# Softmax denominators of an attention unit: key tiles added by VectorE first, one multiplication by ones afterwards

**Profile.** The page is one execution under the profiler, slowest core; times in us unless marked ns, Lnnn a source line. Parts: engine busy times, 40 slices in busy tenths (PEclk is TensorE's granted clock), DMA queues, the critical chain, the costliest instruction groups (busy, mean ns, idle before and its releaser), DMA issues. The chain is left out here.

```text
span 5837.0 us, 104729 instructions
## 1 busy us (share of the span) xinstructions
PE 5553.7 (95%) x33840; PEld 4610.8 (79%) x33840; DVE 3622.7 (62%) x7040; ACT 2584.5 (44%) x3737; POOL 2906.1 (50%) x2620
## 2 busy tenths in 40 slices
PE   8999979999999999999899999999999999999799
PEld 7888856666666666666699999998999999999686
DVE  5444446665666666555566666666666666666466
ACT  2222223333333333233466666666666666666410
POOL 1111213443444444411377777777777777777404
PEclk9999989999999999999899999999999999999899
DMA  6555454333434333343367667776878667676548
GB/s 213 183 172 172 165 163 118 104 113 105 119 111 127 113 104 108 104 124 113 92 133 153 113 132 176 143 151 131 184 175 217 124 120 176 133 153 112 121 175 285
DMA packets 478110, 836.20 MB, mean 143 GB/s; under 512 B 54273, under 2 KB 159490, under 8 KB 475251
## 3 DMA queue, kind: packets, MB, share of 16 engines
q1 hardware_dynamic: 337011, 541.90, 29.2%
q0 software_dynamic: 140928, 292.13, 27.7%
HBM read 501.55 MB, written 332.30 MB: 143 GB/s over the span
## 5 line engine op out<-in xcount | busy, mean ns | idle before, releaser
L1544 POOL DMA_INDIRECT mid_base<-e_rows,e_ox x556 | 1165.2, 2096 | 367.1 <-POOL e_ox L1539 252.5
L1652 DVE TENSOR_TENSOR e_wgu_lo<-e_wgu,e_wgu_hi 128x2048 fp32r<-128x2048 f32 x278 | 637.4, 2293 | 813.9 <-ACT e_wgu_hi L1576 724.8
L1532 POOL DMA_INDIRECT e_xg<-mid_xn,e_ix x556 | 619.9, 1115 | 338.5 <-POOL e_ix L1529 228.5
L1589 ACT CAST e_xT_hi<-e_ps_t 128x512 fp32r<-128x512 f32 x556 | 298.9, 590 | 947.9 <-PE e_ps_t L1717 942.9
L1730 PE MATMUL e_ps_g<-e_xT_hi,e_wgu_hi 128*128 128x256 f32 x2224 | 653.1, 294 | 12.6 <-issue 12.6
L1730 PE MATMUL e_ps_g<-e_xT_lo,e_wgu_hi 128*128 128x256 f32 x2224 | 630.1, 283 | 0.0
L1730 PE MATMUL e_ps_g<-e_xT_hi,e_wgu_lo 128*128 128x256 f32 x2224 | 629.9, 283 | 0.0
L1730 PE MATMUL e_ps_u<-e_xT_hi,e_wgu_lo 128*128 128x256 f32 x2224 | 629.4, 283 | 0.0
L1730 PE MATMUL e_ps_u<-e_xT_lo,e_wgu_hi 128*128 128x256 f32 x2224 | 629.4, 283 | 0.0
L1730 PE MATMUL e_ps_u<-e_xT_hi,e_wgu_hi 128*128 128x256 f32 x2224 | 629.4, 283 | 0.0
L933 POOL DMA_INDIRECT mid_ids<-b_pairs,b_cell x512 | 516.5, 1009 | 148.9 <-issue 147.5
(11 more groups left out here) (241 smaller groups left out, 13598.3 us busy)
## 6 DMA issues: line engine op xcount, KB each, us to landing
b_q<-mid_q_hi SPq DMA_DIRECT2D x128, 256.0 KB
b_xT_hi<-mid_xT_hi SPq DMA_DIRECT2D x32, 1024.0 KB
b_xT_lo<-mid_xT_lo SPq DMA_DIRECT2D x32, 1024.0 KB
mid_base<-b_x SPq DMA_DIRECT2D x32, 1024.0 KB, 6.8
c_cell<-mid_base SPq DMA_DIRECT2D x128, 256.0 KB, 5.4
e_wgu<-in_gate_w SPq DMA_DIRECT2D x62, 512.0 KB
e_wgu<-in_up_w SPq DMA_DIRECT2D x62, 512.0 KB
e_wd<-in_down_w SPq DMA_DIRECT2D x62, 512.0 KB
```

The costliest lines, as they stand in the source:

```text
L1532: pool.indirect_dma_start(xg[s][:, i, :], None, t["xn"], bass.IndirectOffsetOnAxis(ap=ix[s][:, i:i + 1], axis=0))\
L1544: pool.indirect_dma_start(t[f"base{i}"], bass.IndirectOffsetOnAxis(ap=ox[s][:, i:i + 1], axis=0), rows[s][:, i, :], None, compute_op=ALU.a ...
L1589: act.copy(xT_hi[s][:, i * DC // 2 * RB:(i + 1) * DC // 2 * RB], ps_t[i][:, :]).then_inc(xT_hi_ready, 1)
L1652: dve.tensor_tensor(wgu_lo[s][:, :], wgu[s][:, :], wgu_hi[s][:, :].bitcast(F32), ALU.subtract)\
```

**Starting point.**

- median of 3 executions: 5826.78 us (5825.96 to 5835.94)
- profiled execution: 5838.79 us, span 5837.0 us, mean granted clock 0.982
- busy share of the span: TensorE 95%, VectorE 62%, ScalarE 44%, GpSimd 50%
- 1,800 to 2,000 us (inside the attention stage): TensorE 184.43, VectorE 122.53, ScalarE 68.99, GpSimd 90.85 us busy of 200; granted clock 0.97
- instructions on `ps_d`, multiplications by ones: first at 829.9 us, last at 2829.5 us

**Reference program.**

```python
k = _compress(k, conv_w, conv_b)            # 2048 positions -> 512 keys
v = _compress(v, conv_w, conv_b)
k = jnp.concatenate([null_k, k], axis=1); v = jnp.concatenate([null_v, v], axis=1)
dots = jnp.einsum('bhid,bhjd->bhij', q, k) * d ** (-0.5)
dots = jnp.where(q_idx[:, None] < k_idx[None, :], mask_value, dots)   # the null key is never masked
attn = jax.nn.softmax(dots, axis=-1)
out = jnp.einsum('bhij,bhjd->bhid', attn, v)
...
return x + attention(xn) + ffn(xn)          # x: (4, 2048, 512), 16 heads of 32
```

**Patch.** Of the multiplications by ones, one set of four (one per head) remains per unit. VectorE adds a unit's key tiles into a new tile `p_sum` (`add_past`, in slots 6, 8 and 10; the four heads at once, 2,048 elements per partition), the first addition starting from `p_diag`. TensorE multiplies `p_sum` by ones in slot 0 of the following unit; a unit with no past tile multiplies `p_diag` in its own slot 7. `normalise` moves from slot 0 to 1 and `invert` from slots 1-4 to 2-5. ScalarE now also waits for VectorE's addition before it overwrites `p_diag` or `p_past`. To make room in SBUF for `p_sum`, three scratch tiles go: the row maxima write their by-product over the scores in PSUM instead of into `junk`, the hyperbolic tangent goes straight into `gated`, and `bcmp` shares another tile.

```diff
...
@@ (buffers)
-        junk = [sb(f"junk{r}", [P, NC]) for r in range(2)]
+        p_sum = sb("p_sum", [P, HPC, QC])
-        th = sb("th", [P, TB])
-        bcmp = sb("bcmp", [P, 3, EXPERTS])
+        bcmp = tmp[0][:, 0:3, :]
...
@@ -969,11 +970,16 @@
                     dst = p_diag
                     if u and h == 0:
                         act.wait_ge(pv_done, pv_index(u - 1, (u - 1) % NCH) + 1)
+                        if (u - 1) % NCH:
+                            act.wait_ge(dve_summed, past_index(u - 1, 0) + 1)
+                        else:
+                            act.wait_ge(d_filled, u)
                 else:
                     c = past_index(u, kt)
                     dst = p_past[c % 2]
                     if c >= 2 and h == 0:
                         act.wait_ge(pv_done, pv_of_past[c - 2] + 1)
+                        act.wait_ge(dve_summed, c - 1)
                 act.activation(dst[:, h, :], ps_t[i % 2][:, :], ACT.Exp, scale=SCALE).then_inc(t_emptied, 1)
 
             pv_of_past = [pv_index(u, kt) for u in range(NU) for kt in range(u % NCH)]
@@ -989,8 +995,8 @@
                 n = s * HJ + j
                 act.wait_ge(g_filled, n + 1)
                 if n:
-                    act.wait_ge(g_emptied, n)
-                act.activation(th[:, :], ps_f[0][:, :], ACT.Tanh, scale=0.5).then_inc(tanh_ready, 1)
+                    act.wait_ge(h_ready, n)
+                act.activation(gated[:, :], ps_f[0][:, :], ACT.Tanh, scale=0.5).then_inc(tanh_ready, 1)
 
             def split_h(s, j):
                 act.wait_ge(h_ready, s * HJ + j + 1)
@@ -1059,9 +1065,7 @@
                 if w_ == NC:
                     dve.wait_ge(s_last_ready, u // NCH * HPC + h + 1)
                     floor = s_last[:, h:h + 1]
-                if u or i >= 2:
-                    dve.wait_ge(s_emptied, 16 * u + i - 1)
-                dve.tensor_tensor_reduce(junk[i % 2][:, 0:n], S[:, 0:n], mask[:, 2 + NC - n:2 + NC], 1.0, floor, ALU.add, ALU.max,
+                dve.tensor_tensor_reduce(S[:, 0:n], S[:, 0:n], mask[:, 2 + NC - n:2 + NC], 1.0, floor, ALU.add, ALU.max,
                                          mx[:, qt, h:h + 1]).then_inc(s_emptied, 1)
 
             def negate(u):
@@ -1074,9 +1078,22 @@
                                          nm[:, :, 3 * DH:3 * DH + HPC].bitcast(F32), ALU.mult,
                                          ALU.subtract).then_inc(nm_ready, 1)
 
+            def add_past(u, kt):
+                c = past_index(u, kt)
+                dve.wait_ge(t_emptied, t_index(u, kt, HPC - 1) + 1)
+                if kt == 0:
+                    dve.wait_ge(masked, HPC * (u + 1))
+                    dve.wait_ge(d_filled, u)
+                else:
+                    dve.wait_ge(dve_summed, c)
+                earlier = p_sum if kt else p_diag
+                dve.tensor_tensor(p_sum[:, 0:4, :], earlier[:, 0:4, :], p_past[c % 2][:, 0:4, :], ALU.add)\
+                    .then_inc(dve_summed, 1)
+
             def normalise(u):
                 c = u // NCH % DC
                 dve.wait_ge(pv_done, pv_first(u + 1))
+                dve.wait_ge(d_filled, u + 1)
                 dve.wait_ge(t_emptied, t_null(u) + 1)
                 if u:
                     dve.wait_ge(att_ready, u)
@@ -1092,7 +1109,7 @@
             def gate_out(s, j):
                 n = s * HJ + j
                 dve.wait_ge(tanh_ready, n + 1)
-                dve.scalar_tensor_tensor(gated[:, :], th[:, :], 1.0, ps_f[0][:, :], ALU.add, ALU.mult).then_inc(g_emptied, 1)
+                dve.scalar_tensor_tensor(gated[:, :], gated[:, :], 1.0, ps_f[0][:, :], ALU.add, ALU.mult).then_inc(g_emptied, 1)
 
             def up_out(s, j):
                 n = s * HJ + j
...
@@ -1245,10 +1262,10 @@
                                 split_w(9)
                         if k in (6, 8, 10):
                             down_out(s, (k - 6) // 2)
-                    if k == 0 and u:
+                    if k == 1 and u:
                         normalise(u - 1)
-                    if 1 <= k <= QTC and u:
-                        invert(u - 1, k - 1)
+                    if 2 <= k < QTC + 2 and u:
+                        invert(u - 1, k - 2)
                     if u + 1 < NU:
                         if k < 8:
                             row_max(u + 1, 2 * k)
@@ -1259,6 +1276,8 @@
                         split_w((1, 3, 7, 9, 10).index(k) + 1)
                     if k == 9 and u % NCH == 0 and 2 <= u // NCH + 1 < ITEMS:
                         place_null(u // NCH + 1)
+                    if k in (6, 8, 10) and (k - 6) // 2 < u % NCH:
+                        add_past(u, (k - 6) // 2)
                     g, part = (u - 1) // GU_UNITS, (u - 1) % GU_UNITS
                     if 0 <= g < NG:
                         group(g, part * SLOTS + k)
@@ -1328,12 +1347,23 @@
                     pe.wait_ge(t_emptied, t_index(u, kt, HPC - 1) + 1)
                     src = p_past[past_index(u, kt) % 2]
                 first, stop = kt == n, kt == n - 1 or n == 0
-                for dst in (ps_o, ps_d):
-                    for h in range(HPC):
-                        head = slice(h * DH, (h + 1) * DH)
-                        lhs = vc[g % 2][:, kt, head] if dst is ps_o else ones[:, :]
-                        last = pe.matmul(dst[head, :], lhs, src[:, h, :], start=first, stop=stop)
+                for h in range(HPC):
+                    head = slice(h * DH, (h + 1) * DH)
+                    last = pe.matmul(ps_o[head, :], vc[g % 2][:, kt, head], src[:, h, :], start=first, stop=stop)
                 last.then_inc(pv_done, 1)
+
+            def denominators(u):
+                n = u % NCH
+                if n:
+                    pe.wait_ge(dve_summed, past_index(u, n - 1) + 1)
+                else:
+                    pe.wait_ge(masked, HPC * (u + 1))
+                if u:
+                    pe.wait_ge(od_emptied, u)
+                src = p_sum if n else p_diag
+                for h in range(HPC):
+                    last = pe.matmul(ps_d[h * DH:(h + 1) * DH, :], ones[:, :], src[:, h, :], start=True, stop=True)
+                last.then_inc(d_filled, 1)
 
             def gate_up(s, j, a, part):
                 dst = ps_f[a]
@@ -1399,10 +1429,15 @@
                         scores_t(u, kt, h)
                     for kt in pv_slots(n, k):
                         values(u, kt)
+                    if k == 7 and n == 0:
+                        denominators(u)
+                    if k == 0 and u and (u - 1) % NCH:
+                        denominators(u - 1)
                     if k == 10:
                         if u + 1 < NU:
                             turn_max(u + 1)
                         scores_null(u)
+            denominators(NU - 1)
 
 
 def stage_e(nc, t):
```

More of the change, by code:

```diff
@@ L694, in stage_b @@
         pv_done = sem("pv_done")
+        dve_summed = sem("dve_summed")
+        d_filled = sem("d_filled")
         den_ready = sem("den_ready")
@@ L1204, in _ @@
             do(dve.tensor_scalar(start[:, :], start[:, :], float(RB), None, ALU.mult))
-            do(dve.tensor_tensor(bcmp[:, :, :], incl[:, None, :].broadcast_to([P, 3, EXPERTS]),
+            do(dve.tensor_tensor(bcmp, incl[:, None, :].broadcast_to([P, 3, EXPERTS]),
                                  bidx[:, :, None].broadcast_to([P, 3, EXPERTS]), ALU.is_le))
-            do(dve.tensor_reduce(bexp[:, :], bcmp[:, :, :], AX, ALU.add))
+            do(dve.tensor_reduce(bexp[:, :], bcmp, AX, ALU.add))
             dve.tensor_scalar(bexpi[:, :], bexp[:, :], float(EXPERTS - 1), None, ALU.min).then_inc(tables_ready, 1)
```

**Predicted.** The prediction took TensorE to set the attention stage's pace: 5,827 us, less 79 for the ones groups, plus 25 for longer waits on ScalarE and VectorE, gave 5,773 us, between 5,735 and 5,812.

**Outcome.** Change in run time: -2.5%.

The changed kernel took 5,681.75 us (5,672.41 to 5,693.15) against 5,826.98 us before: ratio 0.9749, 95% interval 0.9739 to 0.9760. The profiled execution took 5,677.24 us, span 5,675.5 us.

What follows compares the result with a forecast made beforehand.

Steps and rivals of the forecast that it cites:

- right sum: Attention stage: removing the ones groups of 96 earlier key tiles takes TensorE's path from 296 to 217 us, 79 us off.
- wrong sign of the rest: Attention stage: VectorE's added work was to lengthen TensorE's waits, giving back 25 us of the 79.
- The ones multiplications that go: Attention stage, TensorE: 160 x (0.88 + 0.97) = 296 us before, 224 x 0.97 = 217 us after; 79 us saved.
- 96 additions of 2.29 us: Attention stage, VectorE: additions of 128x2048, about 220 us more, raising its busy share from some 62% to about 75%.
- 25 us of the 79 given back: TensorE's waits for ScalarE's weights and VectorE's split, 76 us together, were estimated to grow by a third.
- The two waits that the estimate was built on: TensorE between 1,200 and 2,900 us: 36 us before transposed scores, 40 us before the down projection; both expected to grow.
- Row maxima written in place bring no saving: VectorE's row maxima, 0.41 us each, writing to PSUM instead of SBUF: no saving counted.
- The strongest rival: Half of each addition, 110 us in all, reaches TensorE through its waits: 31 us lost, 5,858 us; chance of slower 0.07.

Runs made afterwards that it cites:

- run 17: Not a label: 17 is us gained. Kernel before, GpSimd's run of indirect DMAs held back in every fourth unit: 5,807.15 us, ratio 0.9973.

**Why the prediction was wrong: right sum, wrong sign of the rest.**

The change saved 145 us (5,826.98 to 5,681.75) where 54 had been forecast (5,773). The main cause of the surplus: GpSimd's indirect DMAs, issued back to back, made other engines' signals arrive late, and the additions break up their run. Pacing them alone, to three in flight, with no addition and every ones multiplication in place, took the kernel before from 5,824.03 to 5,749.25 us (ratio 0.9884), 75 us. In its profile 75.0 us less lie in the 48 units in which indirect DMAs run, and 0.9 us less in the 12 behind them.

1. *The ones multiplications that go take 79 us off TensorE's path, by the distances between starts (0.88 and 0.97 us).* Right. With the 96 groups put back into the changed kernel it took 5,758.68 us, 77 us more than the 5,681.75 us without them (86 by the ratios, 0.9897 against 0.9749). Left out of the kernel before, they made four units without indirect DMAs 4.9 us shorter, which is 79 / 16.

2. *96 additions of 2.29 us put 220 us more on VectorE, which is then busy for about 75% of the stage.* Right: 2.29 us each, and 1,448 of 1,850 us, 78%. That VectorE could bear it was right too.

3. *VectorE works in order, so what it finishes late should make TensorE's waits grow: 25 us of the 79 given back.* This is the step that failed, and in its sign. The two waits that the estimate was built on fell: TensorE's wait for ScalarE before the transposed scores from 36.4 to 2.2 us, and its wait for VectorE's split before the down projection from 40.4 to 30.2 us. TensorE's idle time in the stage fell from 129 to 70 us. The second wait bought nothing: with the normalisation a slot later and nothing else it fell by as much (49.7 to 32.6 us over the stage) at an unchanged time, and in the kernel paced to three in flight it was 53.6 us. I took the 36.4 us before the transposed scores for a plain shortage of ScalarE or of buffers, which a busier VectorE could only make worse. It was not. Of the 16 units with three past tiles, ScalarE started 4.5 to 5.9 us after the multiplications that it waited for had ended in exactly the 12 in which GpSimd issues indirect DMAs, and at once (0.13 us) in the 4 others. In the unit looked at TensorE then stood for 3.33 us and had a granted clock of 0.52 behind it, the 1.2 GHz level.

4. *What ended that wait.* Not the removal: without the past tiles' ones groups and without additions the wait stayed at 41.5 us and the kernel took 5,762.68 us against 5,824.29. Not the shift of the normalisation by a slot (ratio 0.9998), not the row maxima's by-product written over the scores in PSUM (1.0046), not all side parts together, that is these two and the hyperbolic tangent straight into `gated` (1.0050). With the additions beside those parts and the ones groups in place the ratio was 0.9897. The traces show how: while an addition runs, an indirect DMA of GpSimd takes up to 3.08 us instead of 0.96, so there are pauses in a run that was dense before. Pauses alone are enough, as the kernels with at most three and two indirect DMAs in flight show (0.9884 and 0.9871). In the changed kernel the signal also falls earlier in the run, behind three or four indirect DMAs instead of eight; what that adds was not tried by itself. The Trainium skill, "SBUF — State Buffer", section "Who interferes with whom", says that a VectorE instruction with two inputs in SBUF contends with a GpSimd instruction that reads SBUF. The trace agrees: 72 of 72 indirect DMAs that took over 1.5 us beside an addition ended 0.83 to 0.85 us after it.

5. *Row maxima written in place bring no saving.* There was a loss. In place alone cost 0.46% (0.28 to 0.64), about 27 us. A row maximum took 442 ns instead of 412, but that is not shown to be the reason: the loss lies in the units with indirect DMAs (38 us in 48 units, against 1.8 us in the 12 without). I had not priced the side parts, which together cost 0.5% when the additions were left out.

6. *The strongest rival, half of each addition reaching TensorE, 5,858 us.* It did not happen: TensorE's idle time fell by 59 us.

The account: 77 us for the ones groups; the rest, 68 us, is what the additions bring through GpSimd less what the side parts cost. Those terms do not add up to the microsecond: pacing alone gave 68 to 79 us by ratios and medians, and the additions nearly 90 us beside the side parts, by two kernels that were measured on different occasions. Whether the additions do more than pace GpSimd is open; they were not tried alone in the kernel before. Open, too, is by which way the indirect DMAs hold a signal up. The traces show only that it is late, that it is so after several of them back to back, and that pauses prevent it. Holding the run back in every fourth unit, without pauses, moved the lateness to other waits and gained 17 us. So the gain beyond the 79 us rests on a wait whose cause the prediction did not know.

**What to carry to other kernels.**

When a wait ends well after its producer, by the producer's own row, the length of the wait is not the producer's price: look for what else runs in exactly the units that show it, and compare them with units that don't. An engine off the critical path (here GpSimd, half idle) can cost through its bursts; limiting how many indirect DMAs it has in flight gained 75 us here, moving their run 17. And look at what a new load on VectorE does to GpSimd as well as at its own time.

**What the runs showed of the hardware that was not expected.**

- Runs of 10 or 11 indirect DMAs of GpSimd, one every 1.26 us: a signal from TensorE to ScalarE passed 4.5 to 5.9 us late in 12 of 12 units, against 0.13 us in the 4 units without. With at most two in flight: under 1 us in 12 of 12.
- An addition of 128x2048 on VectorE (2.29 us) stretches an indirect DMA of GpSimd from 0.96 to as much as 3.08 us; 72 of 72 stretched ones ended 0.83 to 0.85 us after the addition.
- 220 us more work on VectorE made the kernel about 1.5% faster than a kernel with the same side parts and without it (ratios 0.9897 and 1.0050).
- VectorE's row maximum with its by-product written to PSUM instead of SBUF: 442 to 443 ns instead of 412.
